# Weighted message sum: messages weighted in PSUM, their bf16 parts subtracted there by TensorE, all casts on ScalarE

### Which function is being tuned?

```python
def _L1_gnn_ref(x, a, e):
    src = a[0]
    tgt = a[1]
    msgs = x[src] * e[:, None]
    out = jax.ops.segment_sum(msgs, tgt, num_segments=x.shape[0])
    return out
...
h = jnp.maximum(_layernorm(x, axis=-1), 0.0)
x = x + _L1_gnn_ref(h, edge_index, edge_weight)
```

### What was edited?

VectorE now multiplies the looked-up features in PSUM, in place. ScalarE casts the high part from there; TensorE subtracts it in PSUM by a product with a negative identity (`take_off`); ScalarE casts the middle part, TensorE subtracts it, and ScalarE casts the low part. The tile `msg` and VectorE's two subtractions are gone. The add-up is issued in two halves of 7 products, one behind each `take_off`. The look-up opens its bank once a turn (`start` only for the first product), so that the later products accumulate onto what stands there, and the next look-up into a bank waits for the low cast.

```diff
--- before.py
+++ after.py
@@ -37,6 +37,7 @@
 UNIT = 4
 WIDE = UNIT * P
 TURN = 14
+HALF_TURN = TURN // 2
 REC = D + DE + 3
 AT_W, AT_SRC, AT_DST = D + DE, D + DE + 1, D + DE + 2
 TALL = 3 * D
@@ -1648,16 +1649,17 @@
                 src_row = [sb(f"{tag}_src_row{r}", [P, TURN * P], BF16, c=c) for r in range(TURNS_L)]
                 src_hot = [sb(f"{tag}_src_hot{q}", [P, TURN * P], BF16, c=c) for q in range(2)]
                 to_hot = [sb(f"{tag}_to_hot{q}", [P, TURN, WINDOW], BF16, c=c) for q in range(2)]
-                msg = [sb(f"{tag}_msg{q}", [P, TURN, D], c=c) for q in range(2)]
+                minus = sb(f"{tag}_minus", [P, P], BF16, c=c)
                 parts = [sb(f"{tag}_parts{q}", [P, TURN, ALL], BF16, c=c) for q in range(2)]
                 wide = sb(f"{tag}_wide", [ALL, WINDOW], c=c)
                 old, new = sb(f"{tag}_old", [LANE, SIDE, D], c=c), sb(f"{tag}_new", [LANE, SIDE, D], c=c)
                 p_got = [ps(f"{tag}_p_got{q}", [P, BANK], c) for q in range(2)]
                 p_sum = ps(f"{tag}_p_sum", [P, BANK], c)
                 p_node = ps(f"{tag}_p_node", [P, BANK], c)
-                s_parts, s_got, s_summed, s_node, s_turn = (sem(f"{tag}_pe_{n}", c) for n in ("parts", "got", "summed", "node", "turn"))
-                v_hot, v_to, v_msg, v_left, v_low, v_new = (sem(f"{tag}_dve_{n}", c) for n in ("hot", "to", "msg", "left", "low", "new"))
-                a_high, a_mid, a_wide = (sem(f"{tag}_act_{n}", c) for n in ("high", "mid", "wide"))
+                s_parts, s_got, s_left, s_low, s_summed, s_node, s_turn = (
+                    sem(f"{tag}_pe_{n}", c) for n in ("parts", "got", "left", "low", "summed", "node", "turn"))
+                v_hot, v_to, v_msg, v_new = (sem(f"{tag}_dve_{n}", c) for n in ("hot", "to", "msg", "new"))
+                a_high, a_mid, a_low, a_wide = (sem(f"{tag}_act_{n}", c) for n in ("high", "mid", "low", "wide"))
                 d_feat, d_old, d_new = (sem(f"{tag}_d_{n}", c) for n in ("feat", "old", "new"))
                 d_info = [sem(f"{tag}_d_info{k}", c) for k in range(2)]
                 d_src = [sem(f"{tag}_d_src{r}", c) for r in range(TURNS_L)]
@@ -1769,22 +1771,9 @@
                             q = (k + u) % 2
                             reach(dve, d_info[k], half_of[k] * DMA + DMA)
                             reach(dve, s_got, n + 1)
-                            reach(dve, v_low, n - 1)
-                            nc.vector.tensor_tensor(msg[q][:, :, :], p_got[q][:, 0:TURN * D].rearrange("p (b f) -> p b f", b=TURN),
-                                                    info[k][:, SLOTS + u * TURN:SLOTS + (u + 1) * TURN].unsqueeze(2).to_broadcast([P, TURN, D]),
+                            got = p_got[q][:, 0:TURN * D].rearrange("p (b f) -> p b f", b=TURN)
+                            nc.vector.tensor_tensor(got, got, info[k][:, SLOTS + u * TURN:SLOTS + (u + 1) * TURN].unsqueeze(2).to_broadcast([P, TURN, D]),
                                                     ALU.mult).then_inc(v_msg, 1)
-
-                        def left(s, k, u):
-                            n = turns_before(s, u)
-                            q = (k + u) % 2
-                            reach(dve, a_high, n + 1)
-                            nc.vector.tensor_tensor(msg[q][:, :, :], msg[q][:, :, :], parts[q][:, :, 0:D], ALU.subtract).then_inc(v_left, 1)
-
-                        def low(s, k, u):
-                            n = turns_before(s, u)
-                            q = (k + u) % 2
-                            reach(dve, a_mid, n + 1)
-                            nc.vector.tensor_tensor(parts[q][:, :, 2 * D:3 * D], msg[q][:, :, :], parts[q][:, :, D:2 * D], ALU.subtract).then_inc(v_low, 1)
 
                         def add_old(s):
                             reach(dve, s_node, s + 1)
@@ -1798,18 +1787,15 @@
                             if NB > BLOCKS:
                                 step(nc.vector.memset(hp[:, BLOCKS:NB, :], 0.0))
                             split_parts(step, hp, feat, slice(0, BLOCKS))
-                            dve.sem_inc(s_parts, 1)
+                            step(nc.vector.tensor_scalar(minus[:, :], identity_b[:, :], -1.0, None, ALU.mult))
 
                             def period(s, k):
                                 known = isinstance(s, int)
                                 for u in range(TURNS_L):
                                     weigh(s, k, u)
-                                    if not (known and s == 0 and u == 0):
-                                        low(*ago(s, k, u - 1))
                                     if u == 4 and not (known and s == 0):
                                         add_old(s - 1)
                                     to_hots(s, k, u, half_of[k])
-                                    left(s, k, u)
                                     if u + 2 < TURNS_L:
                                         hot_rows(s, k, u + 2)
                                     elif not (known and s == LAST):
@@ -1818,7 +1804,6 @@
                             for u in range(2):
                                 hot_rows(0, 0, u)
                             spans(dve, period)
-                            low(LAST, 0, TURNS_L - 1)
                             add_old(LAST)
 
                         both_paths(dve, all_fit, fast, lambda: g_vector(dve))
@@ -1826,18 +1811,25 @@
                     @block.scalar
                     def _(act):
                         def fast():
+                            def piece(k, u, m):
+                                return parts[(k + u) % 2][:, :, m * D:(m + 1) * D]
+
+                            def rest(k, u):
+                                return p_got[(k + u) % 2][:, 0:TURN * D].rearrange("p (b f) -> p b f", b=TURN)
+
                             def high(s, k, u):
                                 n = turns_before(s, u)
-                                q = (k + u) % 2
                                 reach(act, v_msg, n + 1)
                                 reach(act, s_summed, n - 1)
-                                nc.scalar.activation(parts[q][:, :, 0:D], msg[q][:, :, :], ACT.Copy).then_inc(a_high, 1)
+                                nc.scalar.activation(piece(k, u, 0), rest(k, u), ACT.Copy).then_inc(a_high, 1)
 
                             def mid(s, k, u):
-                                n = turns_before(s, u)
-                                q = (k + u) % 2
-                                reach(act, v_left, n + 1)
-                                nc.scalar.activation(parts[q][:, :, D:2 * D], msg[q][:, :, :], ACT.Copy).then_inc(a_mid, 1)
+                                reach(act, s_left, turns_before(s, u) + 1)
+                                nc.scalar.activation(piece(k, u, 1), rest(k, u), ACT.Copy).then_inc(a_mid, 1)
+
+                            def low(s, k, u):
+                                reach(act, s_low, turns_before(s, u) + 1)
+                                nc.scalar.activation(piece(k, u, 2), rest(k, u), ACT.Copy).then_inc(a_low, 1)
 
                             def copy_wide(s):
                                 reach(act, s_summed, s * TURNS_L + TURNS_L)
@@ -1849,6 +1841,7 @@
                                     if u == 1 and not (isinstance(s, int) and s == 0):
                                         copy_wide(s - 1)
                                     mid(s, k, u)
+                                    low(s, k, u)
 
                             spans(act, period)
                             copy_wide(LAST)
@@ -1862,24 +1855,32 @@
                                 n = turns_before(s, u)
                                 q = (k + u) % 2
                                 reach(pe, v_hot, n + 1)
-                                reach(pe, v_msg, n - 1)
+                                reach(pe, a_low, n - 1)
                                 for i in range(TURN):
                                     for m in range(PARTS):
                                         last = nc.tensor.matmul(p_got[q][:, i * D:(i + 1) * D], src_hot[q][:, i * P:(i + 1) * P],
-                                                                hp[:, u * TURN + i, m * D:(m + 1) * D], start=m == 0, stop=m == PARTS - 1)
+                                                                hp[:, u * TURN + i, m * D:(m + 1) * D], start=i == 0 and m == 0, stop=m == PARTS - 1,
+                                                                skip_group_check=i > 0)
                                 last.then_inc(s_got, 1)
 
-                            def add_up(s, k, u):
+                            def take_off(s, k, u, m):
+                                q = (k + u) % 2
+                                reach(pe, (a_high, a_mid)[m], turns_before(s, u) + 1)
+                                nc.tensor.matmul(p_got[q][:, 0:TURN * D], minus[:, :], parts[q][:, :, m * D:(m + 1) * D],
```

(23 more changed lines are left out.)

### What did one profiled run look like?

How to read it: one execution, slowest core, us unless ns; L and a number is a source line. 1 busy time by engine, 2 the same in 40 slices (tenths; PEclk the granted TensorE clock), 3 DMA queues, 4 the chain that set the end, 5 groups by cost and what they waited for, 6 DMA issues and landing times. The chain is left out here.

```text
span 9566.6 us, 291402 instructions
## 1 busy us (share of the span) xinstructions
PE 8299.2 (87%) x92591; PEld 6971.1 (73%) x92591; DVE 6779.3 (71%) x16661; ACT 4474.9 (47%) x10911; POOL 3252.5 (34%) x3133
## 2 busy tenths in 40 slices
PE   1999999999999999999999955777775896998797
PEld 0777777777777777777777733666665896996797
DVE  5898989999998989999899845999998001001100
ACT  0677777777777777777777731222222000000000
POOL 0666666666666666666566500000000000000000
PEclk9999999999999999999999976999998998997898
DMA  5676666676666666666667522333332886883686
GB/s 142 176 191 179 189 180 181 180 187 183 187 182 177 190 178 184 188 182 184 180 183 193 154 53 64 113 113 113 113 113 84 263 294 204 281 294 132 214 295 232
DMA packets 1216586, 1704.01 MB, mean 178 GB/s; under 512 B 397357, under 2 KB 931869, under 8 KB 1212702
## 3 DMA queue, kind: packets, MB, share of 16 engines
q1 hardware_dynamic: 959896, 1472.75, 52.0%
q10 hardware_dynamic: 155458, 135.01, 5.4%
q0 software_dynamic: 100000, 81.80, 2.9%
HBM read 1272.19 MB, written 416.81 MB: 177 GB/s over the span
## 5 line engine op out<-in xcount | busy, mean ns | idle before, releaser
L704 POOL DMA_INDIRECT records<-raw,to_row x3125 | 3251.5, 1040 | 2169.3 <-DVE to_row L751 1286.2
L1101 PE MATMUL p_flow<-w,hidden 128*128 128x64 f32 x9604 | 1344.8, 283 | 73.4 <-ACT hidden L905 17.4
L952 ACT ACTIVATE counted<-p_count 128x512 fp8e4<-128x512 f32 x2401 | 1365.7, 616 | 20.4 <-PE p_count L1119 10.6
L1101 PEld LDWEIGHTS p_flow<-w,hidden 128*128 128x128 f32 x9604 | 1176.0, 193 | 254.4 <-ACT hidden L905 165.8
L1124 PE MATMUL p_fwd<-parts 128*96 128x272 bf16 x4802 | 1336.5, 279 | 0.0
L1119 PE MATMUL p_count<-parts,from_hot 128*128 128x256 bf16 x4802 | 1311.6, 273 | 6.5 <-DVE parts L821 4.4
L1092 PE MATMUL p_hidden<-tall,w_stack 80*128 80x512 f32 (+1 forms) x2450 | 1253.1, 592 | 39.2 <-issue 39.2
L1085 PEld LDWEIGHTS p_tall<-identity,rec 128*80 128x80 f32 x4802 | 554.2, 119 | 671.6 <-issue 664.3
L1123 PE MATMUL p_bwd<-parts,from_hot 128*128 128x113 bf16 x4802 | 1030.7, 215 | 0.0
L905 ACT ACTIVATE hidden<-p_hidden,b 128x512 f32<-128x512 f32 x1225 | 831.4, 679 | 373.3 <-PE p_hidden L1092 356.0
L831 DVE TENSOR_TENSOR total<-p_bwd,total 128x388 f32<-128x388 f32 x1225 | 677.4, 553 | 309.1 <-PE p_fwd L1124 228.6
(11 more groups left out here) (224 smaller groups left out, 14887.5 us busy)
## 6 DMA issues: line engine op xcount, KB each, us to landing
dst_row<-in_dst SPq DMA_DIRECT2D x625, 320.0 KB
l_piece<-counts SPq DMA_DIRECT2D x343, 476.0 KB
l3a_piece<-counts SPq DMA_DIRECT2D x343, 476.0 KB, 4.4
l3b_piece<-counts SPq DMA_DIRECT2D x343, 476.0 KB, 4.4
counts<-counted SPq DMA_DIRECT2D x1176, 136.0 KB
l_src_row<-src_rows SPq DMA_DIRECT2D x343, 448.0 KB, 3.9
src_row<-src_rows SPq DMA_DIRECT2D x1176, 128.0 KB
rec<-records SPq DMA_DIRECT2D x49, 2550.0 KB, 10.9
```

Source lines behind the costliest of these rows:

```text
L704: nc.gpsimd.indirect_dma_start(out=records[z.k], out_offset=bass.IndirectOffsetOnAxis(ap=to_row[z.k][:, m, t:t + 1], axis=0), in_=raw[r][: ...
L952: nc.scalar.activation(counted[r][:, 2 * n:2 * n + 2, 0:MAIN], p_count[n][:, :].rearrange("p (b w) -> p b w", b=2), ACT.Copy, saturate=Tru ...
L1101: last = nc.tensor.matmul(p_flow[:, i * 2 * D:(i + 1) * 2 * D], hidden[q][:, i * P:(i + 1) * P], w2[:, :], start=False, stop=i == cells_in ...
```

### How fast was the old version?

| what | value |
|---|---|
| time, median of 3 | 9564.93 us (9561.23 to 9577.19) |
| profiled execution, its own time | 9568.45 us |
| profiled execution, span | 9566.6 us |
| PE busy, whole span | 8299.2 us (87%) |
| DVE busy, whole span | 6779.3 us (71%) |
| ACT busy, whole span | 4474.9 us (47%) |

### What did the forecast say?

VectorE was taken to bound the weighted sum; without two subtractions its turn, level with TensorE's at 3.2 us, was put at 3.3 us: 0.96 us less times 343, 330 us off, gives 9235 us, range 9180 to 9330.

### What happened to the run time?

Faster: a run takes 2.5% less time than it did.

| what | before | after |
|---|---|---|
| time, median | 9570.85 us (9561.23 to 9577.19, 4 runs) | 9329.01 us (9323.10 to 9336.51, 4 runs) |
| ratio after / before, 95% interval | | 0.975 (0.9738 to 0.9761) |
| profiled execution, span | 9566.6 us | 9327.2 us |
| first to last look-up of the weighted sum | 1460.6 us | 1223.3 us |
| packets of the queue that loads instructions (q8) | 532 | 731 |

The kernel became 2.5% faster, 242 us by the medians. All of it lies in the weighted sum: from its first look-up to its last it takes 237.3 us less (1460.6 against 1223.3 us), 3.57 us a turn instead of 4.26 us.

What follows compares the result with a forecast made beforehand.

Steps and rivals of the forecast that it cites:

- What bounds the stage: Weighted sum: VectorE sets the pace; without both subtractions its turn falls by 1.07 us to about 3.2 us.
- The terms of TensorE's turn: Weighted sum: look-up 1.06 us, add-up 1.65, two products of 0.19 each make 3.1 us; node products bring 3.2.
- Two engines level with each other seldom mesh fully: Weighted sum: VectorE and TensorE, level at 3.2 us, mesh imperfectly, so a turn was put at 3.3 us.
- one length for all turns: Weighted sum: every one of 343 turns takes 3.3 us, 0.96 us less than before, 330 us in all.
- The rival: Follow-up runs' rival at the loop's jump: nearly level engines mesh badly once a pass; moved loop stays 9329 us; no chance given.
- The way to the other side: TensorE's chain: product, cast and handover three quarters of a microsecond over, twice a turn, reach 4.6 us; 9680 us; slower 0.03.

Runs made afterwards that it cites:

- after, 84 fewer: Kernel after, lowest bf16 part's products left out of every look-up for the last three of 14 blocks, 84 instructions less in the loop; 9207.12 us, 0.962 of before.

### Why was the prediction right in direction and wrong in size?

The forecast was 9235 us (9180 to 9330). The measured 9329.01 us lies at the range's upper end; the gain was put at 330 us and was 242. The forecast took 3.3 us for each of the 343 turns of the weighted sum; measured, they averaged 3.57 us, and 0.27 us times 343 is 93 us, the whole miss of 94 us.

**What bounds the stage: right.** The forecast said that VectorE sets the pace and that two subtractions less shorten its turn from 4.26 us by 1.07 us to about 3.2 us. The trace after shows 3.18 us in the middle of a pass.

**The terms of TensorE's turn: right in the sum.** It was reckoned at 3.1 us, and 3.2 us with the node products; with no stall in the stage a turn took 3.21 us. From the look-up's first product to the first one with the negative identity it takes 1.17 us (6303.47 to 6304.64; 1.06 estimated), since that product waits for the high cast, which ends at 6304.58. From start to start a product with the negative identity takes 0.20 us (6304.64 to 6304.84; 0.19 estimated), and 0.35 us to its end (0.35 estimated). A cast of ScalarE takes 543 ns when it reads PSUM, where the row of before gave 577 ns from SBUF. VectorE's multiply in PSUM takes 625 ns instead of 605. As forecast, the two half add-ups fill TensorE while ScalarE casts: in that same turn each starts as soon as the product with the identity lets it.

**"Two engines level with each other seldom mesh fully", 0.1 us a turn: wrong.** With 181 instructions put ahead of the loop, so that its code lies elsewhere, and the same work in it, TensorE was busy for 1049.77 us of 1050 and VectorE for 1049.83, and the kernel took 9211.14 us, 24 us under the forecast. The change of the work alone is worth 3.8% (0.9624 of before), not the 3.4% that was forecast and not the 2.5% that came. The forecast lay as near as it did by luck: this allowance, 34 us of the sum for which the runs showed no need, made up for a part of the stall, which the sum did not have.

**The step that failed: one length for all turns, without asking what the new products do to TensorE's code.** This is the main cause of the miss. The change makes a pass of TensorE's loop 71 instructions longer, 1,718 instead of 1,647, and the longer loop is no longer kept on the chip where it starts. The queue that loads instructions moved no packet in 1000 us of the stage before the change and 178 after it, 9 in each pass of 14 turns. At each of the 22 jumps back TensorE stands still for 3.50 to 4.50 us. Behind the one read in detail its clock is then granted at 0.50, the lower of its two levels (1.2 GHz), and two half add-ups take 1.79 us instead of 0.97. VectorE waits 5.4 us at each jump, 118.4 us in all. The same kernel with 181 instructions ahead of its loop moved 3 packets in those 1000 us, had none of these waits, and took 117.9 us less (9329.01 against 9211.14); its stage took 122.1 us less (1223.3 against 1101.2).

The loop is kept or not by its length and by where it starts. With 90 and with 140 instructions put ahead of its loop, the kernel before stalls too, and TensorE stands still a second time after 41 and after 16 products of the look-up behind the jump; with 110 put ahead of the longer loop of the kernel after, after 14. A product is two instructions, so these second gaps lie where one fixed place in the code would put them, and that place is taken for the end of a block. A packet of the queue is 16.4 KB.

The Trainium skill, "Runtime: NRT & Kernel Launch", section "Instruction fetch mechanics", states that code is fetched in blocks of 16 KiB, 256 instructions, and that a taken branch whose target is not in the current window of two blocks waits for a DMA fetch. The traces agree on the size of a block and on the wait at the jump. They do not agree with a window of two blocks: 1,647 instructions are 6.4 blocks, and that loop ran for 1000 us without a packet. The measurement decides. By blocks of 256, with the gaps above for their ends (two instructions lie between the loop's start and its first product), the longer loop of the kernel after starts an estimated 116 instructions into a block, and every other start follows from how far the loop was moved. All eight kernels then fit the reading that a loop on 7 blocks is kept and one on 8 is not:

| kernel | pass | moved by | start in its block | blocks | packets | time |
|---|---|---|---|---|---|---|
| before | 1,647 | 0 | 82 | 7 | 532 | 9570.85 us |
| before | 1,647 | 34 | 116 | 7 | 533 | 9575.71 us |
| before | 1,647 | 90 | 172 | 8 | 731 | 9687.93 us |
| before | 1,647 | 140 | 222 | 8 | 731 | 9683.4 us |
| after | 1,718 | 0 | 116 | 8 | 731 | 9329.01 us |
| after | 1,718 | 110 | 226 | 8 | 732 | 9370.35 us |
| after | 1,718 | 181 | 41 | 7 | 534 | 9211.14 us |
| after, 84 fewer | 1,634 | 48 back | 68 | 7 | 532 | 9207.12 us |

The last row cannot tell length from place: starting at 68, a loop of 1,718 instructions would also lie on 7 blocks. The second and fifth rows can: same start, 71 instructions apart, one kept and one not. Why 9 packets come in a pass and not 8 is not known.

The rival, that two level engines fall out of step at the jump, would have left the kernel with the moved loop at 9329 us; it took 9211.14. That it was enough for the change to move the loop's start is ruled out too: the kernel before, with 34 instructions put ahead so that its loop starts where that of the kernel after does, stayed at 0.9996 of its time.

**Is the stall dearer now than it would have been before?** Yes. From first to last look-up, the stage of the kernel before took 1460.6 us, and 1566.0 and 1567.6 us with the stall put in by 90 and 140 instructions ahead of the loop: 105 and 107 us more. After the change it took 1101.2 us without the stall, 1223.3 with it and 1261.8 with it at its worst place: 122 and 161 us more. The nearest pair in place is 140 ahead of the old loop and 110 ahead of the new one, where the second gap follows 16 and 14 products: 107 against 161 us. So the change takes 359 us off the stage where neither kernel stalls and 306 us where both stall at that place. That TensorE's idle 1.36 us a turn in the kernel before took up a part of the stall is the likely reason, which no run tested by itself.

How much of the 5.4 us a jump comes from the late code and how much from the lower clock was not taken apart by a run. At the jump shown by the trace VectorE waits 2.11 us for the late look-up and 3.36 us for the add-ups behind it. The second half add-up ends 5.20 us after the look-up's start there (6228.12 to 6233.32) and 3.34 us after it in an ordinary turn (6303.47 to 6306.81), so an estimated 1.9 of these 5.5 us are the clock's and the rest the late code's.

**The way to the other side** (a product, a cast and a handover together three quarters of a microsecond longer than reckoned, 9680 us) did not come near: none of the three is off by more than 0.04 us.

### What carries over to other kernels?

When a change adds products to a hardware loop, count TensorE's instructions in a pass, two to each bf16 product here, as well as its time. Look in the profile at the packets of the instruction queue inside the loop's stretch: in these runs 0 to 5 in 1000 us went with no stall, and 9 a pass with a stall at each jump. A wait that occurs exactly once a pass while all other turns are smooth points to the jump, even where the row names another engine as its releaser. Where a loop has just outgrown what is kept, another start can be worth more than further work on the turn; here it was 118 us of 9329. When a test shortens a loop, count what it takes out ahead of the loop too, since that moves the start.

### What did the runs show of the hardware?

- A loop of TensorE of 1,718 instructions ran with almost no fetches at one start (3 packets in 1000 us) and with 9 packets a pass at another. Between the best and the worst of the three places tried lay 159 us, 1.7% of the kernel, with the same work.
- Behind a stall of 3.79 us the granted clock was 0.50 for the next 5 us, though TensorE had been busy and at 1.00 just before it. In the same kernel with no stall it was 1.00 over 1050 us. The clock also fell at times in the kernel before, with no packet of code: 0.57 from 6086 to 6090 us, where 14 add-up products took 3.34 us instead of 1.82, and VectorE did not wait for them.
- Where a block ends 28, 32 or 82 instructions behind the first product after the jump, TensorE stands still twice at a jump (2.74, 3.71 and 1.53 us for the second gap in the passes shown). In the kernel after, unmoved, where it ends an estimated 138 instructions behind, once (3.79 us).
